# A Trainium2 attention and mixture-of-experts kernel: slots' tokens found by counting, routing in single pieces, one expert a unit

**Profiler page.** The page is one execution under the profiler, slowest core; times in us unless marked ns, Lnnn a source line. Parts: engine busy times, 40 slices in busy tenths (PEclk is TensorE's granted clock), DMA queues, the critical chain, the costliest instruction groups (busy, mean ns, idle before and its releaser), DMA issues. The chain is left out here.

```text
span 2908.0 us, 44313 instructions
## 1 busy us (share of the span) xinstructions
PE 2510.8 (86%) x16093; PEld 1219.3 (42%) x16095; DVE 1931.5 (66%) x2833; ACT 1617.5 (56%) x3264; POOL 1085.5 (37%) x1255
## 2 busy tenths in 40 slices
PE   5999994999999999999999998888787759776946
PEld 3555552344444444444444443333332325443335
DVE  5889885877777777787777778777674534333413
ACT  2555552466677677767677765555554535443721
POOL 3555544122223222332222232111247846674223
PEclk9999996799999999999999999898888879897978
DMA  5888887333444545445444443223325533553259
GB/s 154 226 244 236 233 219 199 74 95 87 140 120 131 154 119 152 114 120 154 122 138 131 125 138 93 82 74 83 66 63 78 81 70 82 115 108 69 49 175 321
DMA packets 424266, 380.69 MB, mean 131 GB/s; under 512 B 99664, under 2 KB 352752, under 8 KB 424048
## 3 DMA queue, kind: packets, MB, share of 16 engines
q1 hardware_dynamic: 371296, 354.50, 44.9%
q0 software_dynamic: 52752, 23.36, 4.2%
HBM read 218.64 MB, written 140.34 MB: 123 GB/s over the span
## 5 line engine op out<-in xcount | busy, mean ns | idle before, releaser
L1224 DVE TENSOR_REDUCE b_block_max<-b_sm 128x8 f32<-128x1024 f32 x1152 | 1353.2, 1218 | 686.6 <-PE b_sm L939 684.0
L1189 ACT ACTIVATE b_probs<-b_st 128x512 f32<-128x512 f32 x2304 | 1255.9, 605 | 724.1 <-PE b_st L962 700.1
L921 PE MATMUL b_sm<-b_ks,b_qs 96*128 96x512 bf16 (+3 forms) x3072 | 734.7, 340 | 132.4 <-DVE b_block_max L1224 106.4
L962 PE MATMUL b_st<-b_qs,b_ks 99*128 99x512 bf16 (+3 forms) x3072 | 785.6, 334 | 35.5 <-DMA b_qs<-b_mrows 28.7
L1436 POOL TENSOR_SCALAR_AFFINE_SELECT b_probs<-b_probs 128x1024 f32<-128x1024 f32 (+1 forms) x320 | 296.0, 929 | 1086.3 <-ACT b_probs L1189 1085.8
L979 PE MATMUL b_acc<-b_probs,b_vv 128*32 128x512 f32 (+3 forms) x6144 | 594.7, 522 | 22.5 <-POOL b_probs L1436 22.3
L921 PEld LDWEIGHTS b_sm<-b_ks,b_qs 96*128 96x128 bf16 x3072 | 282.5, 100 | 489.0 <-DVE b_block_max L1224 199.0
L962 PEld LDWEIGHTS b_st<-b_qs,b_ks 99*128 99x128 bf16 x3072 | 277.9, 99 | 380.7 <-issue 189.7
L939 PE MATMUL b_sm<-b_mask,b_neg_ident 128*128 128x256 bf16 (+1 forms) x1280 | 334.3, 261 | 0.0
L979 PEld LDWEIGHTS b_acc<-b_probs,b_vv 128*32 128x32 f32 x6144 | 175.0, 115 | 296.7 <-issue 218.4
L939 PEld LDWEIGHTS b_sm<-b_mask,b_neg_ident 128*128 128x128 bf16 x1280 | 128.5, 100 | 58.2 <-issue 8.8
(11 more groups left out here) (168 smaller groups left out, 2095.2 us busy)
## 6 DMA issues: line engine op xcount, KB each, us to landing
b_qs<-qk_scratch SPq DMA_DIRECT2D x384, 128.0 KB
b_ks<-qk_scratch SPq DMA_DIRECT2D x384, 128.0 KB
v_scratch<-a_vst SPq DMA_DIRECT2D x128, 256.0 KB, 3.7
b_vv<-v_scratch SPq DMA_DIRECT2D x64, 512.0 KB, 4.5
qk_scratch<-a_main_parts SPq DMA_DIRECT2D x128, 192.0 KB, 3.1
qk_scratch<-a_turned_parts SPq DMA_DIRECT2D x128, 192.0 KB, 3.4
b_pair_y<-b_yo SPq DMA_DIRECT2D x256, 64.0 KB
b_pair_den<-den_scratch SPq DMA_DIRECT2D x256, 64.0 KB
```

What stands on the lines that cost most here:

```text
L921: return nc.tensor.matmul(out[:, col:col + n], qs[r][0:SROWS, h, t * P:(t + 1) * P], ks[r][0:SROWS, h, first:first + n], start=start, stop ...
L962: last = nc.tensor.matmul(st[:, uses % BANKS, col:col + w], ks[r][0:MASK_TERM, h, j * P:(j + 1) * P], qs[r][0:MASK_TERM, h, 512 * (half + ...
L1189: nc.scalar.activation(probs[n % PBUFS][:, h, :], st[:, uses % BANKS, :], ACT.Exp).then_inc(st_read, 1)
L1224: nc.vector.tensor_reduce(to, of, AX.X, ALU.max).then_inc(sm_read, 1)
```

**Starting point.**

| | us |
|---|---|
| median of 3 runs | 2901.46 |
| lowest, highest | 2894.31, 2902.93 |
| profiled execution: its own time | 2909.78 |
| profiled execution: span of its instructions | 2908.0 |
| busy in the span: PE | 2510.8 (86%) |
| DVE | 1931.5 (66%) |
| ACT | 1617.5 (56%) |
| POOL | 1085.5 (37%) |
| mean granted clock of TensorE | 0.93 |

**Reference program.**

```python
xn = _layernorm(x)
s = attention_with_rope(xn, Wq, Wk, Wv) @ Wo.T + bo
h = xn + mha(rmsnorm(xn, g1), w_qkv, w_o)
# _moe(rmsnorm(h, g2)), with t = 8192 tokens, E = 8, TOP_K = 2, CAP = 320
probs = softmax(xf @ w_router)
g, eidx = top_k(probs, TOP_K)                     # two experts a token
fg, fe = g.reshape(t * TOP_K), eidx.reshape(t * TOP_K)
tok_of = jnp.arange(t * TOP_K) // TOP_K
masked = jnp.where(fe[None, :] == jnp.arange(E)[:, None], fg[None, :], -jnp.inf)
vals, idx = top_k(masked, CAP)                    # each expert's best 320 tokens
gates = jnp.where(jnp.isfinite(vals), vals, 0.0)
tok = tok_of[idx]
xe = xf[tok]
hid = relu(einsum('ecd,edf->ecf', xe, w1))
ye = einsum('ecf,efd->ecd', hid, w2) * gates[..., None]
y = zeros_like(xf).at[tok.reshape(-1)].add(ye.reshape(-1, d))
return x + s * silu(h + y)
```

**Change tried.** Four things change together; the matrix products of attention and of the experts, and their values, stay as they are.

1. **The slots' tokens.** A slot c of an expert belongs to the (c+1)th chosen token. choose now keeps running counts over the 64 tiles of each expert (one scan over 8 x 65, add_up), PE makes a table of 512 rows, one for each expert and tile, with the running count after each of its 128 tokens (count_table, 4 products in bfloat16 and 8 in float32), POOL stores it as table_scratch. DVE finds each slot's tile by comparing the tiles' counts with the slot's number, and adding up (three comparisons and three sums). For each expert POOL then gathers the rows of its slots' tiles (table_row, three indirect DMAs), and DVE counts in them (tokens): that gives b_row_of. The 128 scatters, their addresses, the second scan with its passes and the reading back are gone, and so are eight small stores that filled slots_scratch at the start.
2. **The routing's pieces.** DVE calls background(n, second) behind each single group of maxima, and each piece is small. The two best experts of a token are found with maxima and comparisons in place of the ranks.
3. **The times.** A turn of the search has 6 steps in place of 4, so choose starts at n = 469 in place of 438, and the experts at unit 55 (n = 495) in place of n = 502, each with one unit of 9 steps in place of 5; the last product stands at n = 567, in unit 63, and the last adds at n = 570 to 572.
4. **The queues.** w1 and w2 are loaded by SP, w1 behind the rows of the next unit, w2 behind the moves of the last one. Gathers and adds stay on POOL, one a step, gathers at steps 6 to 8, table rows at steps 0 to 2, adds at steps 3 to 5.

```diff
-SEARCH_STEP, SEARCH_PERIOD = GATES_OUT + 4, 4
+SEARCH_STEP, SEARCH_PERIOD, COUNT_AT = GATES_OUT + 4, 6, 4
-CHOOSE_STEP = LIMIT_OUT + 5
-SCATTER_STEP, SCATTERS_A_STEP = CHOOSE_STEP + 16, 3
-TABLE_IN = SCATTER_STEP + -(-2 * TILES // SCATTERS_A_STEP)
-EXPERT_STEP, EXPERT_PERIOD = TABLE_IN + 5, 5
+CHOOSE_STEP = LIMIT_OUT + 6
+TABLE_OUT = CHOOSE_STEP + 13
+EXPERT_UNIT = 55
+TABLE_ROWS_AT, TOKENS_AT, GATHER_AT, FLIP_AT, UP_AT, DOWN_AT, ADD_AT = 0, 4, 6, 2, 3, 7, 3
...
-    e, at = divmod(n - EXPERT_STEP, EXPERT_PERIOD)
+    e, at = divmod(n - STEPS * EXPERT_UNIT, STEPS)
     if 0 <= e < EXPERTS:
-        if at == 0:
+        if at == FLIP_AT:
             return "flip", e, second
-        if at in (1, 2):
-            return "up", e, 2 * (at - 1) + second
-        if at == 3 or not second:
-            return "down", e, 2 * (at - 3) + second
+        if second and UP_AT <= at < UP_AT + FC:
+            return "up", e, at - UP_AT
+        if second and DOWN_AT <= at < STEPS:
+            return "down", e, at - DOWN_AT
+    if second and at == 0 and 1 <= e <= EXPERTS:
+        return "down", e - 1, SLOTB - 1
...
                     if u:
                         move(u - 1)
+                        if 0 <= u - EXPERT_UNIT < EXPERTS:
+                            load_w2(u - EXPERT_UNIT)
...
+                    if 0 <= u + 1 - EXPERT_UNIT < EXPERTS:
+                        load_w1(u + 1 - EXPERT_UNIT)
...
+                    for a in range(EXPERTS * TILES // P):
+                        to = st[:, uses % BANKS, a * P:(a + 1) * P]
+                        nc.tensor.matmul(to, marks[:, a * P:(a + 1) * P], upper[:, :], start=(a == 0), stop=False,
...
+                        for i in range(P // TILES):
+                            last = nc.tensor.matmul(to[i * TILES:(i + 1) * TILES, :], prefix[:, a * P // TILES + i, 0:TILES],
...
-                            v.tensor_tensor(a[:, 0:m, :], hi, lo, ALU.is_gt)
-                            chain(v.tensor_tensor(b[:, 0:m, :], hi, lo, ALU.is_le))
-                            chain(v.tensor_tensor(r[:, 0:m, :], r[:, 0:m, :], a[:, 0:m, :], ALU.add))
-                            chain(v.tensor_tensor(r[:, of:EXPERTS, :], r[:, of:EXPERTS, :], b[:, 0:m, :], ALU.add))
...
+                    elif m == 21:
+                        chain(v.tensor_reduce(top_two[1][:, :], over(b), AX.X, ALU.max))
+                    elif m == 22:
+                        chain(first_of(a, b, top_two[1]))
...
+                    elif 20 <= m < 20 + 2 * SLOTB:
+
+                        k = (m - 20) // 2
+                        if m % 2 == 0:
+                            chain(v.tensor_scalar(slot[:, :, :], prefix[:, :, 1:], slot_number[:, k:k + 1], None, ALU.is_le))
+                        else:
+                            chain(v.tensor_reduce(tile_of[:, k, :], slot[:, :, :], AX.X, ALU.add))
...
+                def tokens(e, second):
+
+                    if second == 0:
+                        dve.wait_ge(row_found[e % 2], 16 * SLOTB * (e // 2 + 1))
+                        for k in range(SLOTB):
+                            n = SIZE[k]
+                            chain(v.tensor_scalar(passing[0:n, 0:P], row_in[e % 2][0:n, k, :], slot_number[0:n, k:k + 1],
...
-                    for group in range(GPU + AHEAD + SLOTS * n, GPU + AHEAD + SLOTS * (n + 1)):
+                    for second in range(SLOTS):
+                        group = GPU + AHEAD + SLOTS * n + second
                         if group < ALL_GROUPS:
                             maxima(group)
+                        background(n, second)
...
-                    if SCATTER_STEP <= n < TABLE_IN:
-                        for m in range(SCATTERS_A_STEP):
...
+                    if 0 <= e < EXPERTS and TABLE_ROWS_AT <= at < TABLE_ROWS_AT + SLOTB:
+                        table_row(e, at - TABLE_ROWS_AT)
+                    if 0 <= e < EXPERTS and GATHER_AT <= at < GATHER_AT + SLOTB:
+                        gather(e, at - GATHER_AT)
+                    if 0 <= e - 2 < EXPERTS and ADD_AT <= at < ADD_AT + SLOTB:
+                        add(e - 2, at - ADD_AT)
```

380 lines of the change are left out of this document (211 added, 169 removed).

**Effect.** Run time went down by 5.7%.

The changed kernel takes 2734.47 us (median of 4 runs, 2727.05 to 2739.96) beside 2898.33 us for the kernel before on the same chip: a ratio of 0.9433, 95% interval 0.9404 to 0.9462, so 5.7% less. The prediction said 2703 us and 6.8% less, with a range of 2652 to 2785. The direction and the range held; the point was 31 us too low. The profiled execution took 2732.7 us by its own time, with a span of 2729.9 and a mean clock of 0.958 (0.930 before). In that execution 177 us are gone; the sum had said 199.

The account below looks back on a forecast made before the run. PE sets the pace without slack, so its waits and extra work add in full. Of 382 us excess 183 stay and 199 go: 2909.8 becomes 2711, scaled to the median 2703 us; range 2652 to 2785.

Parts of the forecast that it names:

- The search: Threshold search units: 30 us of the 64.0 us excess stay, bounds 5 and 64.
- The term of place: Search: threshold's move and first comparison share one step, losing 1.7 us in each of 15 turns, 25 us.
- Softmax and gates: Routing's softmax halves and gates unit: 3 of 6.8, 9 of 13.3 and 5 of 6.9 us stay.
- Choosing and table: Units between search and experts: 12 of 23.2 us stay for choosing, 6 of 77.3 for scatters and table.
- The scatters' own term: Five units bound by POOL's 116 scatters: of 77.3 us excess, 6 stay, so 71 go.
- Experts: Six expert units: 98 us of products plus 24 of waits less 4, so 118 of 190.6 us stay.
- The last unit: Last units, without groups of maxima, leave PE room: 4 us taken off the experts' sum.
- POOL as the next bound: Rival, expert units: POOL at 80% load makes masks late, 11 us more a unit, 2775 us; chance 12%.
- The search by piece: Rival, search: cost goes by piece, not amount; 64 us lost in place of 30, 2740 us; chance 15%.
- Cleaner than I think: Rival, whole sum: all terms near their lower bounds, about 2650 us; chance 13%.
- The ring: Rival, experts: table rows, adds, products and DVE wait on each other in a circle, 2905 us; chance 3%.
- The rule on shared ports: Routing's DVE pieces: two-SBUF-input operations and GpSimd ones lock each other out, adding 4 us; by row durations, nothing.

Follow-up runs that it names:

- the lumped kernel: Changed kernel with both routing pieces of a step put behind its second group of maxima: 2749.26 us, ratio 0.9482.
- the best version: Changed kernel with token counting at step 5, reciprocal at step 8, search pieces behind groups 0, 2, 4, 6: 2663.13 us, ratio 0.9201.

**Why the prediction was right in its direction, and where its sum was off.**

**What bounds the kernel.** That PE sets the pace and every wait or extra product is added in full held throughout: in the expert stretch PE's busy time and its waits for DVE make up the whole length (271.17 + 32.2 + 0.9 = 304.3, the stretch is 304.30).

**The search (30 predicted, 36.8 measured).** For the changed kernel the mechanism held. Over nine units 29.1 us of PE's waits end with DVE's maxima, none above 1.6 us, where the prediction had 20 over ten units; PE is busy for 7.7 us more than in nine quiet ones, at a clock of 0.99. The term of place was mis-sized: 25 us for it was too little. (The prediction has 25 in its sum and 20 in its signs for the same thing.) The edit of places shows it from the other side: with the same amounts and one group more between two pieces, 13.1 us went in nine units. The reading of the kernel before was weaker than its result. The prediction said that its 64 us were three times what is missing by amounts (21), because the work stood in pieces of 2.4 and 1.7 us. With single pieces at the same pace the loss is still 60.4, so the size of the pieces was not the reason; that the longer turn was the right remedy came out all the same, in part by luck.

**Softmax and gates (3, 9 and 5; measured 5.2, 7.3 and 7.1).** Right as a sum, 17 against 19.6.

**Choosing and table (18 predicted, 28.3 measured).** Two waits were missing. Unit 51 waits 8.4 us for the rows of q (above). The kernel before has that wait too, 9.2 us in two, the longest 5.8, between 2046.6 and 2339.6, and my sum had no line for it. And unit 54 ends with the first expert's wait for table rows, 5.9 us on DVE (51.9 in eight waits in the whole run, 46.0 in seven among the experts). The scatters' own term, 71 us gone, was right to 4 us in size, as the kernel without scatters shows, but 20 of them went in unit 55, which the sum had in its last item. One premise was wrong: no scan is gone. Both kernels run two, one for the ties and one for the chosen tokens; what went are three of the four passes behind them. And the price of 2.0 us for a scan was too high. DVE's group of it in the kernel after, 2080 to 2225 (busy us, mean ns of one, idle before):

```profile
L1401 DVE TENSOR_TENSOR_SCAN b_prefix<-b_restart,b_counted 128x520 f32<-128x520 f32 x2 | 2.5, 1230 | 0.0
```

**Experts (118 predicted, 120 measured).** The sum is right by luck: two of its terms are wrong in opposite directions, and 20 of the 71 us that went belong to the scatters. The products: I took 12.3 us of PE for each expert, from a stretch at clock 0.87; it was (271.17 - 7 x 27.44) / 7 = 11.3 a unit at a clock of 0.94. The waits: I took 3 us a unit for everything and said that DVE's wait for table rows reaches PE by 0 to 3 us; it reached it by 4.6. The step that failed is the one that placed the issue of the last table row at ACT's end of step 2 and its landing some 7 us on. The row's issue had the second row's gather and a mask ahead of it in POOL's list, which I had before me and didn't add, 2.6 us; and it landed 9.3 us after its issue in the unit shown, 8.2 to 9.3 in the four units where the trace has this landing. The wait for gathers and the split did go to nothing, as said, and POOL at 67% of the stretch (204.64 / 304.3) was not the bound.

**The last unit.** I gave 4 us back for it and left the tail alone. The last step with all behind it grew from 136.7 to 142.4 us, the masks behind the last add being part of it; the kernel with the adds taken out shows that this isn't to be had by moving them alone.

**From the profiled time to the median.** The profiled execution of before was 8 us above the median shown and I scaled by that, to 2703. The profiled execution of after was 2 us below its median. A difference between one execution and a median of a few is not a property of the kernel to be carried over; without this step the prediction would have been 2711, and the miss 23 us in place of 31, all of it from the sum.

**The rivals.** POOL as the next bound: PE has no waits for masks in the expert stretch, and spreading POOL's work is worth 17 us, not 72. (The rival's own sum slips: 11 us more a unit would be 8 x 11 = 88; and its 96% for POOL among the scatters has no working, busy time and issue of the earlier trace rows give 190.5 of 214.8 us, 89%.) The search by piece: 36.8 us were lost and not 64, and even the lumped kernel, 15 us slower, stays at 49.5. Cleaner than I think: not this kernel, but the best version has it, with 2663 close to the 2650 of that case; what was missing were two distances for DMAs and the spacing of the search's pieces. The ring: DVE's waits for rows were 5 to 8 us, past the 3 us that were to be its sign, and not above 20, which it needed; the sign was set too low. The rule on shared ports ("SBUF: two separate sides" in "SBUF — State Buffer" of the Trainium skill) would have added 4 us to the sum. The passes with two inputs of 512 elements between 2130 and 2155 don't show it, they took 0.68 to 0.70 us each. But the traces agree with it elsewhere. In the kernel before, both scans began while a mask of POOL was running:

```profile
2098.07 1.10 POOL L1436 TENSOR_SCALAR_AFFINE_SELECT b_probs<-b_probs 128x1024 f32<-128x1024 f32 x1 [2.63 <-ACT b_probs L1189]
2098.12 2.12 DVE L1326 TENSOR_TENSOR_SCAN b_route_space<-b_restart,b_route_space 128x512 f32<-128x512 f32 x1
```

Both ended 1.08 us after their mask had. In the kernel after one scan met no mask and the other began just before one: both took 1.23 us, and that mask 2.11 in place of 1.10. So the 2.0 us that I took as the scan's price held 0.8 us of waiting for POOL. No run tells what this costs the kernel as a whole.

**What to carry to other kernels.**

Where an engine off the bound works through a list in order, a wait for a DMA costs what it holds up behind it; so count, for each such wait, from the last issue (with everything ahead of that issue in its own list) to the landing, and place the waiting instruction a step beyond that. Here two such distances, one and two steps of 3 us, were worth 56 us, a third as much as the whole rewrite. And a slower pace helps only together with longer distances: among the experts of the kernel before, either alone gained nothing, and both together 59 us. A change of pace also moves the last piece of work, here into the last unit, where it cost 18 us.
